# Gated memory attention of layer 2: four heads on 32 partitions each, outputs by token, gate chain folded

**Trace summary.** The page is one execution under the profiler, slowest core; times in us unless marked ns, Lnnn a source line. Parts: engine busy times, 40 slices in busy tenths (PEclk is TensorE's granted clock), DMA queues, the critical chain, the costliest instruction groups (busy, mean ns, idle before and its releaser), DMA issues.

```text
span 434.4 us, 9164 instructions; the slowest of 8 cores (432.3 to 434.4 us)
## 1 busy us (share of the span) xinstructions
PE 388.6 (89%) x3079; PEld 266.6 (61%) x3079; DVE 184.2 (42%) x496; ACT 176.3 (41%) x399; POOL 23.5 (5%) x82
## 2 busy tenths in 40 slices
PE   2989988899998999999799898999999899988896
PEld 1777665677554577656567675476666457544574
DVE  1222463266376247721332324233436526775313
ACT  1545363713337233424621323314215624776330
POOL 0601010000011010000000000000010001010000
PEclk9999999999999999999999999999999999999999
DMA  7999900000000000000000000000000000000000
GB/s 166 329 278 265 337 23 0 2 3 0 1 2 2 2 2 2 2 2 0 0 3 2 0 2 0 2 1 0 2 2 0 4 0 2 2 2 2 2 2 12
DMA packets 4635, 15.79 MB, mean 36 GB/s; under 512 B 651, under 2 KB 2475, under 8 KB 3952
## 3 DMA queue, kind: packets, MB, share of 16 engines
q1 hardware_dynamic: 4592, 15.21, 11.9%
HBM read 15.08 MB, written 0.13 MB: 35 GB/s over the span
## 4 chain that ended last, share of the span: by engine, by line
PE 69%; DVE 12%; issue 9%; ACT 7%; DMA 1%; DVEq 1%; ACTq 0%; SPq 0%; POOL 0%; POOLq 0%
PE banks L361 12%; PE banks L448 8%; PE banks L632 4%; PE banks L742 4%; PE banks L542 3%; PE banks L373 2%; PE banks L756 2%; PE banks L777 2%; DVE maxima L924 2%; PE banks L366 2%; PE banks L625 2%; PE banks L1069 2%; PE banks L1015 2%; PE banks L1003 1%; PE banks L1004 1%
## 5 line engine op out<-in xcount | busy, mean ns | idle before, releaser
L361 PE MATMUL banks<-constants 128*128 128x256 bf16 x933 | 117.3, 275 | 0.4 <-ACT arena L1703 0.4
L361 PEld LDWEIGHTS banks<-constants 128*128 128x128 bf16 x933 | 90.6, 98 | 21.5 <-issue 4.5
L866 ACT ACTIVATE arena<-banks 128x512 f32<-128x512 f32 x80 | 44.8, 595 | 25.8 <-PE banks L659 22.0
L924 DVE TENSOR_REDUCE maxima<-banks 128x2 f32<-128x512 f32 x73 | 47.2, 688 | 16.4 <-PE banks L542 11.3
L542 PE MATMUL banks<-key_stacks,query_stacks 64*128 64x256 bf16 x192 | 34.4, 267 | 1.1 <-ACT query_stacks L511 0.8
L632 PE MATMUL banks<-query_stacks,key_stacks 64*128 64x256 bf16 x192 | 30.1, 266 | 4.3 <-DVE maxima L924 3.1
L632 PEld LDWEIGHTS banks<-query_stacks,key_stacks 64*128 64x128 bf16 x192 | 14.2, 94 | 17.5 <-issue 17.2
L742 PE MATMUL banks<-arena,values_and_ones 128*32 128x256 f32 (+1 forms) x304 | 22.6, 381 | 0.0
L369 ACT ACTIVATE squared_tokens<-banks 128x256 f32<-128x256 f32 x14 | 5.4, 383 | 40.8 <-PE banks L366 40.8
L448 PE MATMUL banks<-query_parts,query_selectors 128*128 128x256 bf16 x144 | 20.7, 276 | 1.1 <-DVE query_parts L421 0.6
L384 DVE TENSOR_TENSOR normed_tokens<-banks,inverse_deviation 128x256 f32<-128x256 f32 x12 | 5.1, 425 | 36.0 <-ACT inverse_deviation L379 36.0
(11 more groups left out here) (651 smaller groups left out, 632.0 us busy)
## 6 DMA issues: line engine op xcount, KB each, us to landing
weights<-in_w SPq DMA_DIRECT2D x2, 1378.0 KB, 28.4
weights<-in_w SPq DMA_DIRECT2D x1, 1636.0 KB, 18.4
weights<-in_w SPq DMA_DIRECT2D x1, 1635.5 KB, 14.1
alibi_offsets<-in_offsets SPq DMA_DIRECT2D x2, 512.0 KB
weights<-in_w SPq DMA_DIRECT2D x1, 962.0 KB, 26.5
weights<-in_w SPq DMA_DIRECT2D x1, 961.5 KB, 24.2
key_selectors<-in_kselect SPq DMA_DIRECT2D x1, 768.0 KB, 9.0
query_selectors<-in_qselect SPq DMA_DIRECT2D x1, 768.0 KB, 9.6
```

What stands on the lines that cost most here:

```text
L361: nc.tensor.matmul(PS[:, bank, 0:T], ONES16[:, 0:128], ONES16[:, 0:T], start=True, stop=True)
L866: nc.scalar.activation(PT[:, n % 8, :], turned_bank(n), ACT.Exp, scale=scale).then_inc(heads_raised, 1)
L924: last = nc.vector.tensor_reduce(top, source.rearrange("p (q k) -> p q k", q=TT), AX.X, ALU.max)
```

**Timings so far.**

- time, median of 3 runs: 436.74 us (436.7 to 436.94)
- the profiled execution's own time: 436.45 us
- its span, slowest core: 434.4 us (cores 432.3 to 434.4)
- TensorE busy, with `keep_warm`: 388.6 us, 89%
- VectorE, ScalarE busy: 184.2 us (42%), 176.3 us (41%)
- chain that ended last: TensorE 69%, VectorE 12%, issue 9%, ScalarE 7%
- ACT_TABLE_LOAD, whole kernel: x14, 18.0 us, 1283 ns each; none between 255.3 and 296 us
- granted TensorE clock, 40 slices: 9 tenths or more in every slice
- the stage: 258.25 us (first gate product) to 293.67 us (residual written)

**Reference program.**

```python
ig = gin @ w_igate + b_igate; fg = gin @ w_fgate + b_fgate      # gin = [q, k, v], 4 values a token
log_f = log_sigmoid(fg)
pcs = pad(cumsum(log_f))
log_D = where(causal, pcs[i+1] - pcs[j+1], -inf) + ig[j]
D = exp(log_D - max_j(log_D))
C = (qh @ kh.T) / sqrt(32) * D
n = maximum(abs(sum_j C), exp(-max_j log_D)) + 1e-6
h = (C / n) @ vh
x = x + (h - mean(h)) / sqrt(var(h) + 1e-5) * (1 + ln_weight)  # statistics over the 32 of a head
```

**Modification.** The gate products with the context are made ahead of the normalised tokens. |f + b| comes from ScalarE, and min(f + b, 0) minus the log is taken inside the scan. One bank holds one head's masked exponents (three blocks of 128 x 128, since the fourth is wholly masked): mask, input and minus running maximum are summed there by TensorE, with operands that lie on the head's 32 partitions. The similarities also read 32 partitions. Outputs come by token: 128 tokens x (32 features and the sum) for each of 8 blocks, and mean, denominator and variance are then 128 x 8 columns. Two transposes turn the result back. GpSimd widens the values with a column of ones early in the kernel. Six table loads by hand, `rowsel`, `blkmean` and `blk4` go.

```diff
                 norm_variance(pe, 12)
-                keep_warm(pe, 15, 7)
+                # x2_gf, x2_gi with CTX: four matmuls, 128x256 f32
                 pe.wait_ge(normed, 13)
-                # x2_gi, x2_gf with XN and CTX: six matmuls
-                keep_warm(pe, 32, 7)
...
-                # per head: rowsel x minus_max, ident16 x tri16, CTX x masked queries, CTM and ones x weights
+                nc.tensor.matmul(PS[:, 0, 0:T], W("x2_gf", 0, 128), XN[:, :], start=False, stop=True)
+                nc.tensor.matmul(PS[:, 3, 0:T], W("x2_gi", 0, 128), XN[:, :], start=False, stop=True)
+                for kt in range(TT):
+                    for n in range(MH):
+                        last = similarities(n, kt)
+                keep_warm(pe, 14, 2)
+                pe.wait_ge(mlstm_step, 1)
+                for n in range(3):
+                    mask_decays(n)
+                pe.wait_ge(mlstm_step, 3)
+                mask_decays(3)
+                for kt in range(TT):
+                    for n in range(MH):
+                        add_inputs(n, kt)
+                pe.wait_ge(mlstm_step, 4)
+                for n in range(MH):
+                    take_running(n, 0)
+                for n in range(MH):
+                    take_running(n, 1).then_inc(decays_summed, 1)
+                block_outputs(pe, 0)
+                # two matmuls x2_total x head_rows -> 128x4
+                block_outputs(pe, 1)
+                keep_warm(pe, 3, 4)
+                block_outputs(pe, 2)
+                keep_warm(pe, 3, 4)
+                block_outputs(pe, 3).then_inc(product_ready, 1)
+                keep_warm(pe, 36, 4)
+                # two transposes of x2_normed
+                keep_warm(pe, 6, 3)
...
+        def similarities(n, kt):
+            bank, tokens = causal_queries(kt)
+            return nc.tensor.matmul(similarity_bank(n)[:, bank], CTX[head_block(n), 128 * kt:128 * kt + 128],
+                                    XN[head_block(n), tokens], start=True, stop=True)
+        def add_inputs(n, kt):
+            nc.tensor.matmul(decay_bank(n)[:, bank], x2_input[head_block(n), 128 * kt:128 * kt + 128],
+                             K("first_rows")[head_block(n), tokens], start=False, stop=False)
+        def take_running(n, kt):
+            return nc.tensor.matmul(decay_bank(n)[:, bank], K("minus_first_rows")[head_block(n), :],
+                                    x2_running[head_block(n), tokens], start=False, stop=True)
+        def block_outputs(pe, n):
+            pe.wait_ge(blocks_weighted, n + 1)
+            # three matmuls: x2_weights (128x128, stationary) x x2_values (128x33, moving)
+        def decay_block(act, n):
+            nc.scalar.activation(x2_decays[:, n, :], decay_bank(n)[:, 0:CAUSAL], ACT.Exp)      # 128x384
+        def weigh_block(dve, n):
+            nc.vector.scalar_tensor_tensor(out=x2_weights[:, n, :], in0=similarity_bank(n)[:, 0:CAUSAL], ...)
...
+                nc.scalar.activation(x2_log, PS[:, 0, 0:T], ACT.Abs, bias=C("x2_fb"))
+                # Exp, Ln; then decay_block x4; floor 128x8; Square 128x256; Ln, Exp of 128x8
...
+                # vector: min(f+b, 0); scan(add, subtract); input; running maximum; total; weigh_block x4
+                # then: mean (reduce), centre, denominator (max, max, +1e-6, reciprocal, square: 128x8),
+                # sum of squares (reduce), variance 128x8, rescale, norm (128x256), residual
```

More of the change, by code:

```diff
@@ L62 @@
     ("f1_w1", 1), ("f1_b1", 1), ("f1_w2", 1), ("f1_b2", 1), ("f1_cap", 3),
-    ("a2_lam", 4), ("x2_ib", 1), ("x2_fb", 1), ("x2_lw", 1), ("blk4", 4),
+    ("a2_lam", 4), ("x2_ib", 1), ("x2_fb", 1), ("x2_lw", 1),
     ("f2_b1", 16), ("f2_br", 8),
@@ L89 @@
 ROOT_HD = HD ** -0.5
+CAUSAL = 384
 def of_context(a):
@@ L239, in build @@
         a2_sums = small(16, 2, 2)
[L240 to L251, removed]
+        x2_input, x2_forget, x2_running = arena(0, 256), arena(256, 256), arena(512, 256)
+        x2_cumulated, x2_total, x2_log = arena(768, 256), arena(1024, 256), arena(1280, 256)
+        x2_weights, x2_decays = arena(1536, MH, CAUSAL), arena(3072, MH, CAUSAL)
+        x2_rescaled, x2_normed = arena(4608, 2, 128), arena(4864, 2, 128)
+        x2_centred = arena(5120, 2, 128)
+        x2_values = WT[:, 0:TT * MH * (MDH + 1)].rearrange("p (t h c) -> p t h c", t=TT, h=MH)
+        (x2_mean, x2_den, x2_floor, x2_inverse, x2_inverse2, x2_square_sum, x2_variance, x2_log_variance,
+         x2_rstd) = (small(16 * i, 2 * MH) for i in range(9))
         f2_logit = small(0, 2, 14)
@@ L1071, in hidden_down, with head_block, causal_queries, decay_bank @@
             last.then_inc(hidden_added, 1)
+        def head_block(n):
+            return slice(MDH * n, MDH * n + MDH)
+        def causal_queries(kt):
+            return (slice(0, 256), slice(0, 256)) if kt == 0 else (slice(256, CAUSAL), slice(128, 256))
+        def decay_bank(n):
+            return PS[:, n, :]
+        def similarity_bank(n):
+            return PS[:, 4 + n, :]
+        def outputs_of_block(n, qt):
+            lo = (MDH + 1) * (MH * qt + n)
+            return PS[:, 0, lo:lo + MDH + 1]
@@ new lines, in mask_decays @@
+        def mask_decays(n):
+            nc.tensor.matmul(PS[:, n, 0:CAUSAL].rearrange("p (a b) -> p a b", b=128)[:, 0:3:2, :], ident16[:, :],
+                             repeated(tri16[:, 0:128]), start=True, stop=False, skip_group_check=True)
+        def similarities(n, kt):
+            bank, tokens = causal_queries(kt)
+            return nc.tensor.matmul(similarity_bank(n)[:, bank], CTX[head_block(n), 128 * kt:128 * kt + 128],
+                                    XN[head_block(n), tokens], start=True, stop=True)
@@ new lines, in add_inputs @@
+        def add_inputs(n, kt):
+            bank, tokens = causal_queries(kt)
+            nc.tensor.matmul(decay_bank(n)[:, bank], x2_input[head_block(n), 128 * kt:128 * kt + 128],
+                             K("first_rows")[head_block(n), tokens], start=False, stop=False, skip_group_check=True)
+        def take_running(n, kt):
+            bank, tokens = causal_queries(kt)
+            return nc.tensor.matmul(decay_bank(n)[:, bank], K("minus_first_rows")[head_block(n), :],
+                                    x2_running[head_block(n), tokens], start=False, stop=True, skip_group_check=True)
@@ new lines, in block_outputs @@
+        def block_outputs(pe, n):
+            pe.wait_ge(blocks_weighted, n + 1)
+            nc.tensor.matmul(outputs_of_block(n, 0), x2_weights[:, n, 0:128], x2_values[:, 0, n, :], start=True, stop=True)
+            nc.tensor.matmul(outputs_of_block(n, 1), x2_weights[:, n, 128:256], x2_values[:, 0, n, :], start=True, stop=False)
+            return nc.tensor.matmul(outputs_of_block(n, 1), x2_weights[:, n, 256:384], x2_values[:, 1, n, :], start=False,
+                                    stop=True)
@@ new lines, in decay_block @@
+        def decay_block(act, n):
+            act.wait_ge(decays_summed, n + 1)
+            nc.scalar.activation(x2_decays[:, n, :], decay_bank(n)[:, 0:CAUSAL], ACT.Exp).then_inc(blocks_decayed, 1)
+        def weigh_block(dve, n):
+            dve.wait_ge(blocks_decayed, n + 1)
+            nc.vector.scalar_tensor_tensor(out=x2_weights[:, n, :], in0=similarity_bank(n)[:, 0:CAUSAL],
+                                           scalar=0.1767766952966369, in1=x2_decays[:, n, :], op0=ALU.mult,
+                                           op1=ALU.mult).then_inc(blocks_weighted, 1)
@@ L1073, in hidden_activate, with over_block @@
+        def over_block(columns):
+            return columns.rearrange("p (b o) -> p b o", o=1).to_broadcast([128, 2 * MH, MDH])
         def hidden_activate(act, e):
@@ L1089, in build @@
         scores_masked = nc.alloc_semaphore("scores_masked")
+        decays_summed, blocks_decayed = nc.alloc_semaphore("decays_summed"), nc.alloc_semaphore("blocks_decayed")
+        blocks_weighted = nc.alloc_semaphore("blocks_weighted")
         mask_turned, mask_copied = nc.alloc_semaphore("mask_turned"), nc.alloc_semaphore("mask_copied")
@@ L1487, in _ @@
                 norm_variance(pe, 12)
-                keep_warm(pe, 15, 7)
+                nc.tensor.matmul(PS[:, 0, 0:T], W("x2_gf", 128, 128), CTX[:, :], start=True, stop=False)
+                nc.tensor.matmul(PS[:, 0, 0:T], W("x2_gf", 256, 128), CTX[:, :], start=False, stop=False)
+                nc.tensor.matmul(PS[:, 3, 0:T], W("x2_gi", 128, 128), CTX[:, :], start=True, stop=False)
+                nc.tensor.matmul(PS[:, 3, 0:T], W("x2_gi", 256, 128), CTX[:, :], start=False, stop=False)
@@ L1586, in _ @@
-                pe.wait_ge(activation_ready, 30)
-                nc.tensor.matmul(PS[:, 3, 0:T], K("blkmean"), SQ[:, :], start=True,
-                        stop=True).then_inc(product_ready, 1)
-                keep_warm(pe, 20, 7)
+                for kt in range(TT):
+                    for n in range(MH):
+                        last = similarities(n, kt)
```

(167 more changed lines are left out.)

173 lines of the change are left out of this document (13 added, 160 removed).

**Forecast.** The stage's dependent chain was taken as the bound: banks near 7 us, heads to 10.5, then 4.3, 0.7 and 0.5, near 16, with allowance 17.4. Saving 18 us: 436.7 - 18.0 = 418.7 us, range 415.5 to 423.

**Outcome.** The edit saved 3.8% of the run time.

The changed kernel takes 420.35 us (median of 4 runs, 418.67 to 420.97) against 436.84 us: 16.5 us less. The ratio is 0.9616, 95% interval [0.9585, 0.9647]: faster.

What follows compares the result with a forecast made beforehand.

Steps and rivals of the forecast that it cites:

- the likeliest case: Whole kernel: predicted time of 418.7 us, from a saving of 18 us on 436.7; chance of faster 0.96.
- A shorter stage pays in full: Stage of 35.4 us: the next stage waits for its residual, so all time saved there should leave the kernel's time.
- Gates and banks, "near 7 us": Stage start, from the normalised tokens: masked banks ready near 7 us if row-tiled heads overlap, about 3 us later if not.
- a chain of 4.5 us: Start of the stage: gate product, Abs, Exp, Ln, scan, input and scan, with about 0.08 us between dependent operations.
- The heads, "to 10.5 us": After the banks: four Exps at about 0.5 us, the last weighing and its outputs end at 10.5 us.
- Statistics, transposes, residual, "4.3, 0.7 and 0.5 us": End of the stage: statistics 4.3 us, transposes 0.7 us, residual 0.5 us, ending near 16 us.
- No table load: ScalarE: no table load expected, since Exp and Ln alternated here without one.
- The clock: TensorE: a fall from 2.4 to 1.2 GHz, considered only for a slower outcome, giving back some 20 us with serial row tiles.
- the other side: Slower outcome: half clock in this stage and 36 us of expert products, serial row tiles; about 439 us, chance of slower 0.03.
- My allowance for issue, weight loads and serial row tiles: Whole stage: an extra microsecond for issue and weight loads and some serial row tiles, taking near 16 us to 17.4 us.
- my sum without it: Whole stage: the summed chain up to the residual, near 16 us, before the extra for issue, weight loads and serial row tiles.

**Why the prediction was right.**

The measured 420.35 us lies in the range of 415.5 to 423 us, 1.65 us above the likeliest case. The change makes the kernel faster because one stage, whose chain nothing else overlaps, shrinks from 35.0 us to 15.7 us at full clock between its first gate product and its residual. Of that, 11.5 us are in the heads, where TensorE had been busy for 16.2 of 16.6 us and set the end, with 4.0 us of products a head one after another. Two causes were isolated by runs: passes on separate rows, worth 3.1 us, and outputs that stream 33 columns a block instead of all tokens twice, worth about 3.4 us (an estimate: with the old form added, it took 1.42 us a head and the new one 0.58). Streaming the wholly masked block no longer is another 1.7 us, by an estimate from the old chain (1.84 us a head against 1.42). The same chain had 2.1 us a head for masks and similarities, 8.5 us for four; they are now three groups of 16 short passes ahead of the heads, 2.5 us in all, and the 3.1 us of the separate rows are a part of that difference.

**A shorter stage pays in full: right.** The two cores with a full clock in the profile have spans of 415.0 and 414.9 us, where they had 434.1 and 432.3: 19.1 and 17.4 us less for 19.3 us in the stage, within the 2 us by which cores of one execution differ.

**Gates and banks, "near 7 us": right, and 1.2 us faster.** The first Exp comes 5.8 us after the gate product. I added 32 passes at 0.077 us to a chain of 4.5 us. That price came from column-tiled products of 256 columns; these passes stream 192 on average, for which the same rate gives 0.058 us, and they take 0.86/16 = 0.054 us. The passes with the inputs also ran while VectorE still made the running maximum, so that 1.6 us of passes began 4.2 us after the gate product. With the operands widened to all 128 rows, and the 14 constant products ahead of them left out, a group of 16 passes took 2.62 us, the stage was 3.1 us longer and the kernel took 423.47 us. The Trainium skill, "TensorE: Matmul & The Clock Gate", section "Why this matters for your kernels", says that matmuls on distinct groups of 32 rows run concurrently and gives a factor of 3.07 for four of them at 512 streamed columns. The trace agrees, with 3.0 at 128 and 256 columns.

**The heads, "to 10.5 us": the mis-sized term.** I let ScalarE's Exps set the pace and put 3.5 us between full banks and finished outputs. The Exps took 1.64 us in all and the weighings 1.95 us, done by 266.4 us on core 0; TensorE's outputs, the `head_rows` products and six constant products ran until 269.0 us. That is 5.1 us at full clock, and 7.1 us on the slowest core. It was hidden in part by the banks being early: the outputs ended 10.9 us after the start on core 0, but 13.0 us on core 3. With the old form of outputs and sums added behind the new one, 1.42 us a head, the stage was 5.5 us longer at full clock and the kernel took 427.13 us, so TensorE is what ends the heads.

**Statistics, transposes, residual, "4.3, 0.7 and 0.5 us": right.** On core 0 the normalised blocks are done 4.1 us after the outputs, and the whole part takes 5.3 us. (Of the five VectorE operations of 128 x 256 that I counted on the chain, four are there.) The reciprocal of 128 x 8 takes 0.21 us where 128 x 256 took 1.75.

**No table load: right.** 14 before and after; Abs, Exp, Ln and Square follow each other with none between.

**The clock: the step that failed.** I kept the fall of the clock for the other side, with half speed for 36 us more, and put none in the likeliest case. It fell in 25 of 32 records (8 cores in 4 runs), but for 3.4 us (a mean of 0.87 over 13 us, at half clock while it lasts) or 6.8 us (265.8 to 272.7 us on one core), inside this stage, and recovered there: later windows show 0.99 to 1.00. It costs 1.1 us on a core with a short fall and 2.8 us with a long one, and at least two cores had a long one in every run. With the idle time before the outputs filled from its beginning, the long falls were gone, and the kernel took 418.13 us, 2.2 us less, and ran within 0.7 us. My allowance for issue, weight loads and serial row tiles was not needed for these: the stage ends at 16.2 us at full clock, where my sum without it was 16. It covered a part of what the clock took, and that was luck: at full clock the stage was 1.2 us shorter than the 17.4 us I took for it, and the clock cost a core with a long fall 2.8 us. The two errors have opposite signs and cancel in part. The sum had no term for the clock.

What stays open: why short falls remain with the gap closed; why long ones became rare also when the gap was filled only from 0.5 us on and the constant products between the blocks were left out (2 of 24 records); how the gain in the heads divides among the edits beyond the estimates above; and how much of the 4.3 us at the gates and 3.5 us in the statistics belongs to each of their edits. None of this was tried.

**What to carry to other kernels.**

Where a stage is one chain, count the engine that each part of it waits for, and count the small products behind the last wait as well: here the tail of TensorE, not ScalarE, ended the heads. Make the small dimension the streamed one, and put independent products on different row groups. And when a rewrite makes TensorE's work sparse for a microsecond or two, look at the granted clock of every core, and not at their mean: 21 constant products in the hole were worth 2.2 us here.

**What the runs showed of the hardware.**

- Four row tiles of 32 x 128, float32, in two passes each: 0.054 us a pass, against 0.164 us with all 128 rows (2.62/16), for 192 columns on average.
- An idle stretch of 1.3 us, followed by 33-column and 4-column products in which TensorE counts as fully busy, was followed by a fall from 2.4 to 1.2 GHz on most cores. It came 8.5 us after the first gate product on one core (at 265.8 us) and 10.4 us after it on another (at 267.1 us), though all ran the same products, and 7 of 32 records show none. With mostly 128- and 256-column products in place of the small ones behind the same idle time, 11 of 32 records show a fall, all of them long. With the idle time in the same place cut to 0.1 us, only short falls were left (11 of 32 records).
- A float32 product of 33 streamed columns takes 0.22 us at full clock and 0.43 us at half: it follows the clock, so a small product is no refuge from it.
